# Attention and a quantised layer on one core: where a slot's products with the values stand among the other matrix products

**Profiler page.** How to read it: one execution, slowest core, us unless ns; L and a number is a source line. 1 busy time by engine, 2 the same in 40 slices (tenths; PEclk the granted TensorE clock), 3 DMA queues, 4 the chain that set the end, 5 groups by cost and what they waited for, 6 DMA issues and landing times.

```text
span 660.7 us, 13592 instructions
## 1 busy us (share of the span) xinstructions
PE 591.8 (90%) x4808; PEld 320.4 (48%) x4808; DVE 495.8 (75%) x1259; ACT 444.0 (67%) x894; POOL 453.3 (69%) x638
## 2 busy tenths in 40 slices
PE   3469999999899999999999989999999999999960
PEld 1225455555455555555555545555554555554320
DVE  5267767887788888888888878888888887878123
ACT  3113766877768786777768676777767687767741
POOL 2332757868687777868697867868696876858652
PEclk9976999999999999999999989999999999999996
DMA  4462130414132231414141221404141222200100
GB/s 97 118 150 65 30 108 8 130 19 119 35 89 64 50 87 37 119 19 127 27 114 40 76 61 28 126 19 131 23 118 36 73 57 47 82 18 19 35 17 16
DMA packets 83892, 43.48 MB, mean 66 GB/s; under 512 B 30672, under 2 KB 83728, under 8 KB 83728
## 3 DMA queue, kind: packets, MB, share of 16 engines
q1 hardware_dynamic: 82752, 42.34, 25.4%
q10 hardware_dynamic: 1072, 0.27, 0.2%
HBM read 8.66 MB, written 4.19 MB: 19 GB/s over the span
## 4 chain that ended last, share of the span: by engine, by line
PE 30%; POOL 26%; ACT 14%; SPq 12%; issue 9%; DMA 4%; DVE 3%; ACTq 1%; POOLq 0%; DVEq 0%
POOL probs L851 14%; PE pv_ps L414 11%; ACT probs L553 10%; PE max_ps L441 7%; SPq L310 5%; PE score_ps L392 4%; DMA q_rows<-m_parts 3%; SPq L296 3%; POOL ln L820 3%; POOL kf L893 2%; DVE neg_max L677 1%; ACT xqT L622 1%; POOL k L891 1%; PE score_ps L395 1%; PE aux_ps L423 1%
## 5 line engine op out<-in xcount | busy, mean ns | idle before, releaser
L677 DVE TENSOR_REDUCE neg_max<-max_ps 128x1 f32<-128x352 f32 (+15 forms) x768 | 377.2, 525 | 110.2 <-PE max_ps L441 107.0
L553 ACT ACTIVATE probs<-score_ps 128x512 f32<-128x512 f32 x640 | 345.7, 605 | 118.4 <-PE score_ps L392 100.7
L851 POOL TENSOR_SCALAR_AFFINE_SELECT probs<-probs 128x512 f32<-128x512 f32 x256 | 277.8, 1100 | 130.4 <-ACT probs L553 130.2
L441 PE MATMUL max_ps<-k_max,q_rows 104*128 104x32 bf16 (+15 forms) x1024 | 243.0, 303 | 13.5 <-DVE neg_max L677 8.3
L414 PE MATMUL pv_ps<-probs,v_ones 128*32 128x512 f32 (+3 forms) x2048 | 178.5, 443 | 11.3 <-POOL probs L851 5.3
L441 PEld LDWEIGHTS max_ps<-k_max,q_rows 104*128 104x128 bf16 x1024 | 123.0, 149 | 131.3 <-DVE neg_max L677 81.9
L392 PE MATMUL score_ps<-q_rows,k_rows 107*128 107x512 bf16 x256 | 87.6, 385 | 6.4 <-DMA q_rows<-m_parts 6.2
L414 PEld LDWEIGHTS pv_ps<-probs,v_ones 128*32 128x32 f32 x2048 | 47.9, 109 | 77.5 <-issue 58.6
L395 PE MATMUL score_ps<-q_rows,k_rows 107*128 107x384 bf16 x256 | 77.4, 328 | 2.3 <-ACT probs L553 2.2
L396 PE MATMUL score_ps<-q_rows,k_rows 107*128 107x128 bf16 x256 | 55.7, 218 | 0.0
L399 PE MATMUL score_ps<-q_rows,k_rows 107*128 107x256 bf16 x256 | 40.9, 273 | 0.6 <-ACT probs L553 0.2
(11 more groups left out here) (89 smaller groups left out, 526.5 us busy)
## 6 DMA issues: line engine op xcount, KB each, us to landing
q_rows<-q SPq DMA_DIRECT2D x144, 128.0 KB
xa<-in_L_attn_x_dram SPq DMA_DIRECT2D x16, 256.0 KB, 4.9
xr<-in_L_attn_x_dram SPq DMA_DIRECT2D x64, 64.0 KB, 2.4
out_dram<-o_sb SPq DMA_DIRECT2D x64, 64.0 KB, 2.1
k_max<-kf SPq DMA_DIRECT2D x16, 144.0 KB
k_max<-kf SPq DMA_DIRECT2D x16, 108.0 KB
q_rows<-one_hot SPq DMA_DIRECT2D x3, 512.0 KB, 5.3
q_rows<-m_parts SPq DMA_DIRECT2D x96, 8.0 KB, 2.6
```

Of the source, the lines that this page charges most:

```text
L441: s = pe.matmul(max_ps[:, k % 3, n * width:n * width + width], half[:, i:8 * T:NTILE], k_max[ring][0:K_MAX, n64, PAIR * second:PAIR * seco ...
L553: act.activation(probs[kind][:, 512 * n:512 * n + 512], score_ps[:, (ring + chunk) % 3], ACT.Exp, scale=SCALE).then_inc(exp_done, 1)
L677: dve.tensor_reduce(neg_max[:, p, tiles[0]:tiles[0] + n], src, AX_X, ALU.max, negate=True).then_inc(max_done, 1)
L851: pool.affine_select(out=v, in_=v, compare_op=ALU.is_ge, fill=0.0, base=0, pattern=[[0, 4], [1, TQ], [TQ, 8]], channel_multiplier=-1).then ...
```

**Starting point.**

| | before |
|---|---|
| time, median of 3 (lowest to highest) | 664.43 us (661.08 to 667.23) |
| the profiled execution's own time | 662.45 us |
| its span | 660.7 us |
| TensorE busy | 591.8 us (90%) |
| VectorE busy | 495.8 us (75%) |
| ScalarE busy | 444.0 us (67%) |
| GpSimd busy | 453.3 us (69%) |
| granted TensorE clock, mean | 0.972 |
| products with the values (line 414), busy | 178.5 us |
| tiles for the maxima (line 441), busy | 243.0 us |
| reductions of the maxima (line 677), busy | 377.2 us |

**Computes.**

```python
def attn(x):                       # x: layernormed, (16, 512, 128)
    latent = x @ Wc_down           # to 64
    q = (latent @ Wq_up).reshape(B, T, 16, 8)
    kv = latent @ Wkv_up
    k, v = kv[..., :8], kv[..., 8:]
    att = einsum('bthd,bsd->bhts', q, k) / sqrt(8)
    att = softmax(where(causal, att, -inf))
    return einsum('bhts,bsd->bthd', att, v).reshape(B, T, 128) @ Wc_proj

def ffn(x):                        # x: layernormed
    x_dq = clip(round(x / scale), -127, 127) * scale
    return einsum('bsi,oi->bso', x_dq, ternary_weight - 1.0) + bias

x = x + attn(layernorm(x))
x = x + ffn(layernorm(x))
```

**Modification.** In each slot the call of `products` moves from between the first and the second place of maxima to behind the second place and the third product of scores. Nothing else is changed; no other engine's program is touched.

```diff
                     next(steps, None)
                     if m:
                         maxima(it - 1, rm, 4 * slot)
-                    if b:
-                        products(it - 2, rb, slot)
                     if m:
                         maxima(it - 1, rm, 4 * slot + 1)
                     next(steps, None)
+                    if b:
+                        products(it - 2, rb, slot)
                     if m:
                         maxima(it - 1, rm, 4 * slot + 2)
                     next(steps, None)
```

**Outcome.** Run time went up by 2.0%.

The changed kernel takes 676.27 us (median of 4 runs, 673.39 to 682.69), beside 664.97 us for the kernel before (4 runs). The recorded ratio is 1.0195, with a 95% interval of 1.0143 to 1.0248 (the two medians alone give 1.017): the change makes the kernel slower by 1.4 to 2.5%.

A forecast was written before the change was run, and what follows sets the result against it. TensorE was taken to set the pace. Waits saved and lost netted to between 0.1 and 0.4 us more a turn; 0.2 was taken, 16 x 0.2 = 3 us, giving 667 us, between 655 and 679.

The forecast's parts named there:

- TensorE sets the pace: From 150 to 550 us TensorE is 96 to 97% busy, so each wait saved or added on it counts in full.
- both waits of the products with the values: TensorE's waits there for the copy (0.23 us a turn) and GpSimd's mask (0.22) should vanish: 0.45 us a turn.
- the 0.22 us forecast for the mask: At the products with the values, TensorE's wait for GpSimd's mask should vanish, saving 0.22 us a turn.
- the maxima's weight loads stand 46.0 us for VectorE: At the maxima, weight loads wait 46.0 us for VectorE, multiplications only 1.1; the products are the filler while VectorE empties banks.
- the fourth step in slot 0 waits for VectorE: In a turn's first slot, without the filler, the fourth small step of tiles waits for VectorE until about 357.15.
- the fifth step: In the first slot, it waits for VectorE until 357.34, so the products with the values start near 357.45.
- The term of the sum: First slot: products with the values end near 358.5, old order done by 358.1; 0.4 us lost, copy's wait already netted.
- The start of the other half: Where the other half of the maxima begins: an estimated 0.2 us lost, not looked at closely.
- VectorE, fed earlier in the other ten slots, may catch up: In the other ten slots VectorE gets tiles earlier; if it catches up, a turn grows by only 0.1 us.
- The sum, 3 us: Whole kernel: a turn taken to grow by 0.2 us, times 16 turns, makes 3 us slower.
- within 1%: Whole kernel: time within 1% of the kernel before, chance 0.43; slower by over 1% had 0.30, faster 0.27.

**Why the kernel became slower, and where the prediction was off.**

The main cause: a turn (one sequence's share of the work) has twelve slots, and at the start of each half of the maxima, in slots 0 and 6, four small steps of tiles now come one behind the other, while VectorE, which has to reduce each step to free its bank, still works off what the half before left. In slot 0 the fourth step finds none of the three banks free and stops TensorE for 0.46 us, in slot 6 the third does, for 0.48 us, and the products with the values, which in the old order ran in that time, stand behind it. The two slots grow from 3.12 to 3.81 and from 3.99 to 4.69 us, 1.4 us a turn. With the old order put back in these two slots alone the kernel was within 0.3% of the kernel before (ratio 1.0033, interval 0.9987 to 1.0080); with the new order in these two alone it took 683.57 us, beside 662.47 for the kernel before (in the profiled execution 6.0 us of the difference come from TensorE's clock falling to half in slots 6 and 7 of three turns). That it is VectorE's lateness was shown for slot 0 by shortening VectorE's last operation ahead of it by 0.40 us (three quarters of the output left out): the slot became 0.40 us shorter and slot 6 did not move. For slot 6 no run took VectorE's work away; there it rests on the traces, where the stop ends with the reduction, and on the one turn that has no statistics of the second layer ahead of slot 6: 3.99 us before and 4.00 after.

Point by point:

- That TensorE sets the pace, so that waits count in full, held in slots 0, 6 and 8, but not all the way: slot 9 ends in a wait for the transfer of the split maxima, and there gains and losses made elsewhere are partly taken up. It became 0.3 us shorter in the median when the others grew, and 0.2 us longer than before when only the two slots were put back.
- That both waits of the products with the values (for ScalarE's copy and for GpSimd's mask) vanish, 0.45 us a turn, held in the trace: neither is in the list of waits any more, and slot 8 went from 2.61 to 2.38 us, the 0.22 us forecast for the mask. But slot 8 took 2.33 us in its old order too when slots 0 and 6 alone had the new one, and 2.41 us when it had the new one and they the old: either is enough.
- That the maxima's weight loads stand 46.0 us for VectorE behind the products with the values was the right place to look, but the size misleads. Set against the end of the reduction that frees each bank, 22 of these 77 waits (5.2 us) ended with it; in the other 55 it had ended 0.6 us or more before, and the load stood behind the products themselves. In the changed kernel 52 of 106 waits, 22.2 us, end with the reduction. This difference, 17 us in 400, is what the change brought out.
- That the fourth step in slot 0 waits for VectorE, and that the products with the values start near 357.45 (1.98 us into the slot), came out: the fourth step starts 1.74 us into it and the products 2.00. But the fifth step, whose wait was to end last ahead of the products, stands behind them in the new order, so that this time came out well is in part luck. The term of the sum was mis-sized at its other end by the same misreading. The old order was said to be done at 358.1 by the end of a row of six products; that row also holds the step of the third place, the fifth step, which comes behind the products with the values in the new order. The like end is the start of that step, 2.35 us into the slot before and 3.00 us after. So the loss is 0.65 to 0.70 us and not 0.4.
- The start of the other half, "which I did not look at closely", was put at 0.2 us. It lost 0.70 us, the same as slot 0. This is the largest error: it is 0.5 us a turn, about 6.5 us in 13 turns.
- That VectorE, fed earlier in the other ten slots, may catch up did not come about: its waits for tiles were 67.8 us in 400 where they had been 67.0. The third product of scores, now ahead of the products with the values, cost a little that the sum did not have: slots 1, 5, 7 and 11 are together 0.16 us longer, and back at their old lengths when that product alone was put behind.
- The sum, 3 us, was therefore too small: 1.4 us a turn lost in two slots and 0.16 in four, against 0.23 us saved at slot 8 and about 0.3 taken up in slot 9, and in 13 turns where the sum counted 16. The measured difference of the medians was 11.3 us. The time lay in the stated range, 655 to 679 us, but the likeliest case had been "within 1%", and it was slower by 2%.

What is partly open: why the kernel with the old order in slots 0 and 6 only is not faster than the kernel before. In the medians its turns are shorter in slots 0, 6 and 8 by 0.08, 0.06 and 0.20 us, longer in slots 1, 5, 7 and 11 by 0.16 together, and longer in slot 9 by 0.20, where the transfer ends the wait; that adds up to nothing. But no run took the transfer's delay away, so how much of a gain it swallows is not shown.

**What to carry to other kernels.**

A long block of products on one engine that other engines don't feed at that moment is a buffer in time: what stands behind it gets a microsecond (here) to be made ready. Before such a block is moved, look for the places where the consumer behind it has a backlog and the producer has several short steps, since a ring of three banks holds three steps however short they are. Of four small steps in a row the fourth stopped here in one slot, and in the other the third. A wait that shows only on the weight load and not on the product may be one that this block hides, but it may as well be the load standing behind the block: compare it with the time at which the engine that it names was done. Here the hidden wait turned real in two slots of twelve. Comparing the two orders needs the same instruction at both ends, not the end of a printed group that joins several steps.

**What the runs showed of the hardware.**

The granted clock fell to half in the middle of the run, with TensorE hardly idle. With the new place in slots 0 and 6 alone, the windows around one such stretch read:

```profile
266.00:272.80 6.80, 6.18 (x52) 3.56 (x51) 5.57 (x19) 4.04 (x8) 6.26 (x10) 1.00 0.43 112
272.80:279.60 6.80, 6.80 (x38) 3.93 (x38) 2.23 (x6) 3.36 (x8) 3.72 (x9) 0.51 0.67 174
279.60:286.00 6.40, 6.40 (x52) 3.00 (x54) 5.70 (x14) 5.87 (x14) 4.51 (x5) 0.98 0.17 45
```

The middle window is at 0.51, so at 1.2 GHz and not 2.4 (at 2.4 for its first 0.2 us), and the engine was busy for 6.18 of the 6.80 us before it; slot 7 of that turn took 5.58 us, where it otherwise takes 2.96. The window before it holds slot 6's waits for VectorE (0.15 and 0.47 us), and the tiny products of 16 columns (line 518 of the kernel before) begin 0.64 us ahead of the fall, at 272.36 and 273.00. The Trainium skill, "TensorE: Matmul & The Clock Gate", section "A second HAM failure mode: psum-queue depth-cycling", tells of a kernel that lost its clock through frequent short idle times between groups of products while it cycled through PSUM banks. These rows agree with that as far as they go; but the profiled execution of the whole change has the same waits in the same slots and no such stretch between turns 3 and 15, and the one stretch of the kernel before (388.3 to 391.7) follows a single wait of 2.1 us for the split maxima, so what decides it is not shown here.

At the end of the program, where little is left to multiply, the clock is at half in both kernels, for the last 13.0 us before (647.7 to 660.7) and the last 31.6 us after:

```profile
643.60:675.20 31.60, 12.97 (x70) 5.99 (x70) 8.19 (x19) 6.44 (x14) 9.01 (x12) 0.50 0.08 17
```

From the start of turn 16 to the end the kernel before took 84.2 us and the changed one 87.5, which is 3.3 of the 3.8 us that lie outside turns 3 to 15. The changed order with a quarter of the output computed met the half clock only in its last stretch, as the kernel before did:

```profile
655.90:668.30 12.40, 1.22 (x8) 0.69 (x8) 2.85 (x4) 2.23 (x5) 2.30 (x4) 0.50 0.10 21
```

It took 83.1 us for that part, 4.4 less, of which 0.4 are its shorter slot 0. So the longer stretch at half clock, some 4 us, can account for the 3.3; these are single executions, and no run was made for it alone. The clock differs between executions of one kernel: the mean clock of the whole change was between 0.953 and 0.984 in its four runs.
